# Message products of a graph layer: half of them as three matmuls on rounded parts, with the router's products and rank tiles moved

## What was changed

The units 0, 1, 4, 5, 8, 9, 12 and 13 of each batch take their message product as a "three". For that ScalarE rounds the messages of the even tiles once a batch, and each of these units' A once (into the room of the other parity of xTH); VectorE subtracts for the messages' rest, and GpSimd for the rest of A (into xTL). The other eight units stay in float32. The lag is 4 units, and four fronts stand between the taps. The router's products go to their own room (the buffer hab, in place of W), so they no longer wait for the rank tiles of the batch before. The rank tiles 5 to 7 are laid in two pieces behind units 1 to 8, where they were whole behind units 1, 3 and 5; the sum of the products moves from unit 8 to unit 10, and the row of weights by one unit.

```diff
-LAG = 3
-W_AT, W_LAST = 11, 10
+LAG = 4
+W_AT, W_LAST = 12, 10
+AHEAD_AT, BEHIND_AT = {1: 5, 4: 6, 7: 7}, {3: 5, 5: 6, 8: 7}
-EARLY = {3: 0, 5: 1, 7: 2}
+EARLY = {2: 0, 4: 1, 6: 2, 7: 3}
...
+        prod = hab[:, :, PH:PH + HALF].rearrange("p k (t d) -> p k t d", d=D)
+        msgH, msgL = (v[:, PH:PH + HALF].rearrange("p (t d) -> p t d", t=TH) for v in (bH, bL))
+        def AH(b, k):
+            return xTH[:, 1 - b % 2, k % 2 * HALF:(k % 2 + 1) * HALF]
+        def AL(b, k):
+            return xTL[:, 1 - b % 2, k % 2 * HALF:(k % 2 + 1) * HALF]
+        SPLIT_UNITS = [u for u in range(NU) if u // NH % 2 == 0]
...
@@ GpSimd
+            def lo_of_A(b, us):
+                for u in us:
+                    k = part_of(u)
+                    pool.wait_ge(AH_ok, NSP * b + k + 1)
+                    nc.gpsimd.tensor_tensor(AL(b, k), A[u % NA], f32(AH(b, k)), ALU.subtract).then_inc(AL_ok, 1)
...
+                lo_of_A(b, SPLIT_UNITS[0:4])
+                if not first:
                     products(b - 1, 1 - q)
+                lo_of_A(b, SPLIT_UNITS[4:6])
+                if not first:
                     base_rows(b - 1, 1 - q)
-                    if b > 1:
-                        rows_by_rank(b - 2, q, 0)
-                        rows_by_rank(b - 2, q, 1)
+                lo_of_A(b, SPLIT_UNITS[6:8])
+                if b > 1:
+                    rows_by_rank(b - 2, q, 0)
+                    rows_by_rank(b - 2, q, 1)
@@ ScalarE
+                nc.scalar.activation(msgH, msgF[:, 0::2, :], ACT.Copy).then_inc(msgH_ok, 1)
...
+            def hi_of_A(b, u):
+                k = part_of(u)
+                wait(act, A_ok, b, NU, u + 1)
+                if k > 1:
+                    wait(act, nm_ps, b, NU, SPLIT_UNITS[k - 2] + 1)
+                nc.scalar.activation(AH(b, k), A[u % NA], ACT.Copy).then_inc(AH_ok, 1)
...
                     nc.scalar.activation(E[:, u % NE, :], Db[u % NH][:, :], ACT.Exp,
                                          scale=-1.0).then_inc(exp_ok, 1)
+                    if u > 0 and in_parts(u - 1):
+                        hi_of_A(b, u - 1)
...
                     if h == 0:
                         wait(act, d_ok, b - 2, NH, NH)
+                        wait(act, nm_ps, b - 1, NU, SPLIT_UNITS[-1] + 1)
                     nc.scalar.activation(xT[:, q, half(h)], Db[h][:, :], ACT.Copy).then_inc(xT_ok, 1)
@@ VectorE
+            def lo_of_messages(b):
+                wait(dve, msgH_ok, b, 1, 1)
+                TT(msgL, msgF[:, 0::2, :], f32(msgH), ALU.subtract).then_inc(msgL_ok, 1)
...
-                wait(dve, nm_ps, b, NU, u + 1 - NA)
+                if u >= NA and in_parts(u - NA):
+                    wait(dve, AL_ok, b, NSP, part_of(u - NA) + 1)
+                else:
+                    wait(dve, nm_ps, b, NU, u + 1 - NA)
...
                     weigh(b, u)
+                    if u == 0:
+                        lo_of_messages(b)
...
-                        if u in (1, 3, 5):
-                            rank(b - 2, q, 5 + u // 2)
-                        if u == 5:
+                        if u in AHEAD_AT:
+                            rank_tiles_ahead(b - 2, q, AHEAD_AT[u])
+                        if u in BEHIND_AT:
+                            rank_tiles_behind(b - 2, q, BEHIND_AT[u])
+                        if u == 8:
                             indices(b - 2, q, 1)
-                    if not first and u == (7 if last else 8):
+                    if not first and u == (8 if last else 10):
                         node_weights(b - 1, 1 - q)
@@ TensorE
-                    MM(Nb[h][:, :], msgF[:, t, :], A[v % NA], start=t == 0, stop=t == T - 1).then_inc(nm_ps, 1)
+                    if in_parts(v):
+                        k = part_of(v)
+                        wait(pe, msgL_ok, b, 1, 1)
+                        wait(pe, AL_ok, b, NSP, k + 1)
+                        three(Nb[h][:, :], lambda n: (msgH, msgL)[n][:, t // 2, :], AH(b, k), AL(b, k),
+                              t == 0, False).then_inc(nm_ps, 1)
+                    else:
+                        MM(Nb[h][:, :], msgF[:, t, :], A[v % NA], start=False, stop=t == T - 1).then_inc(nm_ps, 1)
```

More of the change, by code:

```diff
@@ L226, in build, with in_parts, part_of @@
         N_PARAM = 10
+        SPLIT_UNITS = [u for u in range(NU) if u // NH % 2 == 0]
+        NSP = len(SPLIT_UNITS)
+        def in_parts(u):
+            return u // NH % 2 == 0
+        def part_of(u):
+            return SPLIT_UNITS.index(u)
         T0_TAPS, T0_FREE = N_W // N, -(-(N_W + (K2 + KO) * D) // N)
@@ L260, in build @@
         nmH_ok, nmL_ok = sem("nmH_ok"), sem("nmL_ok")
+        msgH_ok, msgL_ok, AH_ok, AL_ok = sem("msgH_ok"), sem("msgL_ok"), sem("AH_ok"), sem("AL_ok")
         gate_ps = sem("gate_ps")
@@ L456, in products @@
                 pool.wait_ge(xn2_ok, b + 1)
-                wait(pool, rank_ok, b - 1, T, T)
+                pool.wait_ge(bL_ok, b + 2)
                 for h in range(NH):
                     ts = slice(h * TH, (h + 1) * TH)
-                    nc.gpsimd.tensor_tensor(W[:, half(h)].rearrange("p (t d) -> p t d", t=TH), R[:, q, ts, 0:D],
+                    nc.gpsimd.tensor_tensor(prod[:, h], R[:, q, ts, 0:D],
                                             wr.unsqueeze(1).broadcast_to([P, TH, D]), ALU.mult).then_inc(prod_ok, 1)
@@ L565, in relu_conv1 @@
             def relu_conv1(b):
+                if b > 1:
+                    act.wait_ge(dot_ok, b - 1)
                 for h in range(NH):
@@ L611, in relu_msg @@
                     nc.scalar.activation(m, m, ACT.Relu).then_inc(msg_ok, 1)
+                wait(act, msg_ok, b, NH, NH)
+                wait(act, g1_ps, b, 1, 1)
+                nc.scalar.activation(msgH, msgF[:, 0::2, :], ACT.Copy).then_inc(msgH_ok, 1)
             def common_part(b):
@@ L626, in row_of_weights @@
                 wait(act, wt_ps, b, NH, h + 1)
+                wait(act, rank_ok, b - 1, T, T)
                 nc.scalar.activation(W[:, half(h)], bank_[:, :], ACT.Copy).then_inc(W_ok, 1)
@@ L956, in node_weights @@
                 wait(dve, prod_ok, b, NH, NH)
-                nc.vector.tensor_reduce(wv[:, :], W[:, :].rearrange("p (t d) -> p t d", t=T), mybir.AxisListType.X,
+                nc.vector.tensor_reduce(wv[:, :].rearrange("p (k t) -> p k t", k=NH), prod, mybir.AxisListType.X,
                                         ALU.add).then_inc(dot_ok, 1)
@@ L960, in node_weights, with rank_tiles_ahead @@
                 TS(R[:, q, :, R_W], wv[:, :], col(V_BR), None, ALU.add).then_inc(w_ok, 1)
-            def rank(b, q, t):
-                w, k = R[:, q, t, R_W:R_W + 1], t % 2
+            def rank_tiles_ahead(b, q, t):
                 dve.wait_ge(efL_ok, 2 * min(B, b + 2 + (t > 4 and b < B - 2)))
@@ L970, in rank, with rank_tiles_behind @@
                 else:
-                    TS(junk[:, k, 0:t * P], W[:, 0:t * P], w, None, ALU.is_ge, ALU.add,
+                    TS(junk[:, t % 2, 0:t * P], W[:, 0:t * P], R[:, q, t, R_W:R_W + 1], None, ALU.is_ge, ALU.add,
                        accum_out=acc[:, 0, t:t + 1])
+            def rank_tiles_behind(b, q, t):
+                w, k = R[:, q, t, R_W:R_W + 1], t % 2
                 TS(junk[:, k, t * P:N], W[:, t * P:], w, None, ALU.is_gt, ALU.add, accum_out=acc[:, 1, t:t + 1])
@@ L976, in rank @@
                 i.then_inc(rank_ok, 1)
+            def rank(b, q, t):
+                rank_tiles_ahead(b, q, t)
+                rank_tiles_behind(b, q, t)
             def indices(b, q, h):
@@ L1099, in last_products @@
                 dve.wait_ge(xn2_ok, B)
-                dve.wait_ge(rank_ok, T * (B - 1))
+                dve.wait_ge(dot_ok, B - 1)
                 for h in range(NH):
                     ts = slice(h * TH, (h + 1) * TH)
-                    TT(W[:, half(h)].rearrange("p (t d) -> p t d", t=TH), R[:, 1, ts, 0:D],
+                    TT(prod[:, h], R[:, 1, ts, 0:D],
                        wr.unsqueeze(1).broadcast_to([P, TH, D]), ALU.mult).then_inc(prod_ok, 1)
```

## The program it belongs to

```python
x = x + gnn(layernorm(x), adj)
x = x + routed_ffn(layernorm(x))

def gnn(x, mask):
    h = relu(bn(conv1d(x^T, w1)))
    x_conv = relu(bn(conv1d(h, w2, 17 taps)) + x^T)^T
    s = x @ w_se.T + b_se                        # 3 numbers per node
    A = exp(-squared_distance(s, s)) * mask      # 1024 x 1024
    msg = relu(x @ w_msg.T + b_msg)
    x_nmp = A @ msg                              # the message product
    return gru_cell(concat(x_conv, x_nmp), x)

def routed_ffn(x):
    w = x @ wr + br                              # one weight per node
    idx = the 511 nodes of largest w             # by rank
    y = (gelu(x[idx] @ w1 + b1) @ w2 + b2) * w[idx]
    return x with y in the rows idx, 0 elsewhere, + x
```

## The kernel as it stood

| what | value |
|---|---|
| median of 3 runs | 623.82 us |
| the profiled execution: its own time / its span | 624.29 / 622.3 us |
| TensorE busy | 572.5 us (92%) |
| VectorE, ScalarE, GpSimd busy | 427.0 (69%), 338.6 (54%), 281.1 us (45%) |
| chain that ended last, share of TensorE | 82% |
| granted TensorE clock, mean | 0.977 |
| exponential of a unit on ScalarE, 128x512 | 597 ns |
| two normalised tiles on ScalarE | 0.87 us |
| weighting of a unit on VectorE, 128x512 | 685 ns |
| router products of a batch / base rows on GpSimd | 2.33 / 2.64 us |
| from one tap matmul's start to the next | 0.23 us |

### One profiled run, no edit

One profiled execution on the slowest core, in us unless ns is written; L12 is line 12 of the kernel. 1 busy time (PEld: TensorE's weight loads), 2 busy tenths in 40 slices (PEclk: granted clock), 3 DMA queues, 4 the chain that ended last, 5 costly groups with the idle time before them and its releaser, 6 DMA issues.

```text
span 622.3 us, 8069 instructions
## 1 busy us (share of the span) xinstructions
PE 572.5 (92%) x2592; PEld 415.8 (67%) x2592; DVE 427.0 (69%) x1002; ACT 338.6 (54%) x590; POOL 281.1 (45%) x335
## 2 busy tenths in 40 slices
PE   3999999999999999999999999999999997797590
PEld 2776787678767876787678866886688666454350
DVE  5855474688768877787778787868688686467120
ACT  3853586458744774477547754675464633343240
POOL 2700083208381747164616561665235522656463
PEclk9999999999999999999999999999999997999796
DMA  8620600260037003700370016001610160031210
GB/s 296 228 61 17 255 1 0 73 267 1 2 97 275 1 2 94 278 2 1 90 281 3 1 51 259 30 1 48 251 41 1 48 202 23 30 99 43 68 38 29
DMA packets 34392, 55.77 MB, mean 90 GB/s; under 512 B 2338, under 2 KB 23861, under 8 KB 34224
## 3 DMA queue, kind: packets, MB, share of 16 engines
q1 hardware_dynamic: 30256, 48.95, 22.3%
q0 software_dynamic: 4096, 6.33, 3.0%
HBM read 44.74 MB, written 14.75 MB: 96 GB/s over the span
## 4 chain that ended last, share of the span: by engine, by line
PE 82%; issue 7%; DVE 5%; POOL 2%; ACT 2%; DMA 0%; POOLq 0%; DVEq 0%
PE N L1278 16%; PE C L1157 10%; PE C L1158 10%; PE C L1159 10%; PE M L1258 9%; PE D L1254 4%; PE N L1371 3%; PE M L1158 2%; PE M L1159 2%; PE M L1157 2%; PE D L1190 2%; PE D L1157 2%; PE D L1159 2%; PE D L1158 2%; PE D L1166 1%
## 5 line engine op out<-in xcount | busy, mean ns | idle before, releaser
L658 ACT ACTIVATE tr<-D 128x512 f32<-128x512 f32 x128 | 76.5, 597 | 106.3 <-PE D L1254 85.2
L1258 PEld LDWEIGHTS M<-cst,adjb 128*128 128x128 f32 x512 | 62.9, 140 | 40.7 <-issue 20.3
L1254 PE MATMUL D<-V,U 128*128 128x512 f32 x128 | 88.8, 694 | 0.0
L452 POOL TENSOR_TENSOR ga<-xT,gn 128x512 f32<-128x512 f32 x16 | 20.6, 1290 | 145.3 <-ACT gn L700 145.3
L946 DVE TENSOR_TENSOR tz<-tr,M 128x512 f32<-128x512 f32 x64 | 43.7, 685 | 51.9 <-ACT tr L658 39.4
L1258 PE MATMUL M<-cst,adjb 128*128 128x128 f32 x512 | 77.2, 273 | 1.9 <-DVE ga L946 1.9
L495 POOL DMA_INDIRECT sel<-R,ridx x64 | 64.6, 1009 | 21.7 <-issue 17.7
L1278 PE MATMUL N<-ga,msgF 128*128 128x512 f32 x128 | 64.5, 594 | 0.4 <-DVE ga L946 0.4
L1278 PE MATMUL N<-tz,msgF 128*128 128x512 f32 x128 | 64.2, 593 | 0.0
L946 DVE TENSOR_TENSOR ga<-tr,M 128x512 f32<-128x512 f32 x64 | 43.7, 683 | 27.3 <-ACT tr L658 15.7
L1157 PE MATMUL C<-ef,wc 128*128 128x512 f32 x136 | 56.1, 413 | 0.0
(11 more groups left out here) (222 smaller groups left out, 1416.9 us busy)
## 6 DMA issues: line engine op xcount, KB each, us to landing
adjb<-in_adj SPq DMA_DIRECT2D x7, 4096.0 KB, 13.2
adjb<-sel SPq DMA_DIRECT2D x8, 516.0 KB, 6.4
out<-R SPq DMA_DIRECT2D x8, 512.0 KB
xall<-in_x SPq DMA_DIRECT2D x7, 512.0 KB
adjb<-in_adj SPq DMA_DIRECT2D x2, 1024.0 KB, 7.7
adjb<-in_adj SPq DMA_DIRECT2D x1, 2048.0 KB, 7.8
adjb<-in_conv_w SPq DMA_DIRECT2D x1, 1088.0 KB, 6.3
sel<-R,ridx POOLq DMA_INDIRECT x64
```

The lines of the kernel that those rows point to most:

```text
L658: nc.scalar.activation(E[:, u % NE, :], Db[u % NH][:, :], ACT.Exp, scale=-1.0).then_inc(exp_ok, 1)
L1254: MM(Db[h][:, :], U[:, t * P:(t + 1) * P], V[:, half(h)], start=True, stop=True).then_inc(d_ps, 1)
L1258: i = TR(Mb[h][:, k * P:(k + 1) * P], adjb[:, h * TH + k, t * P:(t + 1) * P], ident)
```

## Forecast, written ahead of the run

TensorE was taken as the bound in the adjacency stage. From 623.8 us, minus 9.9 (units in parts), minus 4.5 (rank stalls), plus 6 (ScalarE waits) gave 615.4 us; the forecast was 615.0 us, range 610.5 to 620.

## Measured

Slower: a run takes 1.7% more time than it did.

The changed kernel takes 634.69 us (median of 8 runs, 633.06 to 636.95); the kernel before, run beside it, 624.27 us (8 runs, 621.73 to 625.05). The ratio is 1.0173, 95% interval 1.0155 to 1.0192: slower, where 615.0 us had been forecast. The profiled execution (its own time is 636.1 us) has a span of 634.0 us and a granted clock of 0.977, the same clock as before.

The account below looks back on a forecast made before the run.

Parts of the forecast that it names:

- One unit per 1.525 us, with TensorE as the bound: In the adjacency stage TensorE's matmuls follow each other without a gap, one unit per 1.525 us.
- 0.155 us saved for each unit in parts: Three rounded matmuls replace the float32 message product; a unit takes 1.37 us, saving 9.9 us in 64 units.
- The stalls around units 8 and 9: VectorE's rank work delays distances by 0.75 us in each of six batches; smaller, later pieces remove most of 4.5 us.
- GpSimd's new subtractions, 1.29 us each: Eight GpSimd subtractions per batch, about 1.29 us each, fit within the lag of four units, 5.7 us.
- ScalarE's copies make units 5 to 9 wait some tenths each: ScalarE's load of 10.9 us between units 1 and 6 costs about 1 us a batch, 6 us in all.
- The prediction's way to a slower time: The chain to GpSimd's subtraction passes the lag; TensorE waits 1.5 us per pair of units: 634 us; slower: 0.09.

## Review

### Why the prediction was wrong

The cause of the loss is that VectorE's instructions are held by GpSimd's. In batches 2 to 6 of the changed kernel three instructions, each between two weightings (the multiplication of a unit's exponential with its mask), stood still until a tensor-tensor of GpSimd was over: the router's bias add (8 columns, 1.82 us, free 0.23), the indices (4 columns, 1.26 us, free 0.16) and the rest of a convolution operand (1.62 us, free 0.68). Together they lost 3.6 us a batch against 1.4 us before, where indices and operand were held for 1.12 and 1.16 us. The weighting that follows comes late, and TensorE's transposes wait for it. With the bias add alone turned into a reduction the kernel took 624.4 us in place of 634.7; with the same instructions in another order, so that bias add and indices fall into GpSimd's gaps, 621.5 us; with the operand moved too, 617.9 us. The kernel before took 623.3 us beside them.

The Trainium skill states this in "SBUF — State Buffer", section "SBUF: two separate sides": VectorE and GpSimd share one pair of SBUF ports under an exclusive lock, which VectorE needs with two inputs in SBUF (against a GpSimd instruction that reads SBUF) or in a two-port mode, and whoever comes second waits for the whole instruction. The traces agree: two held instructions end within 0.04 us of GpSimd's and the third, the operand, 0.55 us after it; those with a tensor in PSUM, the reductions and the counts of the rank tiles keep their times. Whether the bias add ran in such a mode no trace shows; the runs show that it is held and that a reduction of the same sums is not.

Point by point:

- One unit per 1.525 us, with TensorE as the bound: right for the kernel before. After, in units 9 to 14 of batches 2 to 6, VectorE is what the transposes wait for.
- 0.155 us saved for each unit in parts, 9.9 us in all: right. In batch 0, which has no router work, it was 0.149 us, so 9.5 us in all.
- The stalls around units 8 and 9 come from the rank work laid there (rank tile, sums, indices, operand, each at its own cost), and smaller, later pieces remove most of 4.5 us: this is the step that failed. Those 0.75 us a batch came with indices and operand held behind the products, which the sum had no term for. They also stood in five batches and not in six, so 3.8 us were there to win. The trace before showed the hold in its single records (0.16 or 1.12 us for the same 4 columns), which a mean over the group hides. The new places added collisions: with the parts undone and the places kept the kernel took 630.7 us, 1.05% slower than before. The stall of a batch went from 0.75 to 3.7 us.
- GpSimd's new subtractions, 1.29 us each, lie off TensorE's path and cost nothing: sized right (1293 ns), but they hold VectorE's indices and operand, and they push the base rows back onto the bias add. Cutting them to 8 columns took the time to 621.5 us.
- ScalarE's copies make units 5 to 9 wait some tenths each, about 1 us a batch, 6 us in all: not so. Up to unit 9 the intervals of batch 4 are those of batch 0, within 0.05 us, and no wait of TensorE among the units names ScalarE.
- The prediction's way to a slower time, TensorE waiting for the rest of A, gave 634 us. That this is near the measured time is luck: no wait of TensorE names GpSimd's rest.
- Not in the sum at all: 2.0 us more behind the last unit. TensorE's wait ahead of the first matmul of the feed-forward part is 5.2 us against 3.3, and an addition of VectorE in the last GRU starts 1.96 us late. It does so too with the bias add turned into a reduction (1.97 us), and not with the same instructions in another order. What it waits for stays open.

### What to carry to other kernels

Before moving work to GpSimd, or moving GpSimd's work in time, list which VectorE instructions with two SBUF tensors, or of a kind that is seen held, fall beside it; a tiny one can stand for the whole of GpSimd's instruction and carry that stall to TensorE. Look for the same small instruction with two durations in the trace, and read the single records, since a group's mean hides them. The cure can be free: another order, or an instruction kind that is not held, brought 10 to 17 us here without any work taken away from the matmuls.

### What the runs showed of the hardware

- The hold lasts to the end of the GpSimd instruction that is running, not of its successor: behind two products in a row in the kernel before (298.71, 2.33 us in all) the indices were released after the first, at 299.91.
- A held instruction is not over with the hold: the operand of 0.68 us ended 0.55 us after GpSimd's instruction (303.76 against 303.21). The additions of 4 and 8 columns, 0.16 and 0.23 us when free, ended 0.02 and 0.04 us after it. So between 0.13 and 0.19 us of each ran during the hold.
- GpSimd is held in its turn: its two products took 2.80 us where the held operand ran on into them, and 2.36 us with the operand moved away. The base rows of the kernel before took 2.64 us behind a held operand, and 2.17 us in the changed kernel.
- Where GpSimd gets work out of the way, its next work moves up into the same place: with the subtractions cut, the products held the operand instead (1.70 us).
- Three rounded matmuls save 0.149 us against one float32 product of 512 columns, at a granted clock of full speed (batch 0, changed kernel against the one before), and 0.154 us against the changed kernel with only the parts undone (60.60 against 61.83 us for the batch).
